# A scan over head groups written out on every engine, with parameters read in place and the B-C products copied by ScalarE

**Trace summary.** How to read it: one execution, slowest core, us unless ns; L and a number is a source line. 1 busy time by engine, 2 the same in 40 slices (tenths; PEclk the granted TensorE clock), 3 DMA queues, 4 the chain that set the end, 5 groups by cost and what they waited for, 6 DMA issues and landing times.

```text
span 1975.8 us, 30114 instructions
## 1 busy us (share of the span) xinstructions
PE 1839.7 (93%) x9452; PEld 1409.6 (71%) x9452; DVE 1400.2 (71%) x1972; ACT 1155.0 (58%) x2354; POOL 777.0 (39%) x693
## 2 busy tenths in 40 slices
PE   3899997999999999999999999999999999996777
PEld 2687875777777777777777777777777777774333
DVE  6644445788778686977786778778776877775655
ACT  3443345667676765757675767566756666572231
POOL 1830122346335524553363346335533562332211
PEclk9899998999999999999999999999999999998897
DMA  2233533344234423432342244234424342222001
GB/s 83 75 111 107 144 106 102 103 124 152 81 126 132 138 66 123 145 112 80 123 160 86 92 134 155 68 115 132 144 68 137 123 139 80 91 86 84 0 0 42
DMA packets 172626, 206.00 MB, mean 104 GB/s; under 512 B 11601, under 2 KB 116433, under 8 KB 172370
## 3 DMA queue, kind: packets, MB, share of 16 engines
q1 hardware_dynamic: 172498, 204.32, 33.0%
HBM read 200.35 MB, written 3.93 MB: 103 GB/s over the span
## 4 chain that ended last, share of the span: by engine, by line
PE 69%; issue 11%; DVE 9%; ACT 4%; POOL 4%; DMA 2%; SPq 1%; DVEq 0%; POOLq 0%; ACTq 0%
PE PS L1211 19%; PE PS L1265 15%; PE PS L1221 12%; PE PS L1254 7%; PE PS L1170 7%; PE PS L1179 3%; DVE acc L890 3%; PE PS L1232 2%; DMA csb<-cs_rows 2%; ACT acc L593 1%; DVE E L909 1%; POOL small L350 1%; POOL wx_lo L319 1%; DVE total L939 1%; POOL lstat L501 1%
## 5 line engine op out<-in xcount | busy, mean ns | idle before, releaser
L890 DVE SCALAR_TENSOR_TENSOR acc<-PS,par,acc 128x510 f32<-128x510 f32 (+2 forms) x480 | 356.1, 742 | 237.8 <-ACT acc L593 236.6
L615 ACT ACTIVATE E<-csb,gb 128x256 f32<-128x256 f32 (+1 forms) x1024 | 381.2, 449 | 89.0 <-PE PS L1254 78.2
L319 POOL TENSOR_TENSOR wo_lo<-wo_raw,wo_hi 128x512 fp32r<-128x512 f32 x128 | 164.3, 1284 | 503.1 <-ACT wo_hi L639 503.1
L1211 PE MATMUL PS<-xn_hi,wx_hi 128*128 128x512 f32 x640 | 269.1, 420 | 32.4 <-DVE acc L890 17.6
L909 DVE TENSOR_TENSOR E<-E,cbm 128x768 f32<-128x768 f32 x256 | 293.4, 1151 | 0.0
L1211 PE MATMUL PS<-xn_lo,wx_hi 128*128 128x512 f32 x640 | 253.5, 396 | 0.0
L1211 PE MATMUL PS<-xn_hi,wx_lo 128*128 128x512 f32 x640 | 252.7, 395 | 0.0
L599 ACT ACTIVATE thc<-acc 128x512 f32<-128x512 f32 x160 | 101.1, 632 | 206.4 <-DVE acc L890 206.4
L337 POOL TENSOR_TENSOR sqsum<-sqsum,sq 128x512 f32<-128x512 f32 x112 | 145.0, 1295 | 188.8 <-ACT sq L634 187.3
L1221 PE MATMUL PS<-xn_hi,wg_hi 128*128 128x512 f32 x512 | 211.2, 412 | 0.0
L1254 PE MATMUL PS<-E,xT 128*64 128x256 f32 (+1 forms) x2048 | 200.3, 334 | 8.3 <-DVE E L909 6.4
(11 more groups left out here) (171 smaller groups left out, 3387.5 us busy)
## 6 DMA issues: line engine op xcount, KB each, us to landing
csb<-cs_rows SPq DMA_DIRECT2D x128, 768.0 KB, 5.1
wo_raw<-out_wT_in SPq DMA_DIRECT2D x128, 256.0 KB, 2.7
wx_raw<-in_wT_in SPq DMA_DIRECT2D x80, 256.0 KB, 2.9
wg_raw<-in_wT_in SPq DMA_DIRECT2D x64, 256.0 KB, 2.9
xb_raw<-gate_wT_in SPq DMA_DIRECT2D x28, 256.0 KB, 3.0
xb_raw<-up_wT_in SPq DMA_DIRECT2D x28, 256.0 KB, 3.3
dw_raw<-down_wT_in SPq DMA_DIRECT2D x28, 256.0 KB, 2.6
total<-hid_in SPq DMA_DIRECT2D x2, 1024.0 KB, 6.5
```

Of the source, the lines that this page charges most:

```text
L319: nc.gpsimd.tensor_tensor(lo, value, hi.bitcast(F32), ALU.subtract).then_inc(done, 1)
L615: a = nc.scalar.activation(E[:, c % 2, b, h, ROWS[s]], csb[:, c % 2, h, b, ROWS[s]], ACT.Exp, bias=gb[:, p, 2 * b + s, 2 * c + h:2 * c + h ...
L890: nc.vector.scalar_tensor_tensor(out=dst, in0=by_batch(PS[:, BX, :])[:, :, 0:SEQ - k], scalar=tap_par(p, t, 3 - k), in1=dst, op0=ALU.mult, ...
L1211: a = mm(PS[:, BX, :], (wx_hi, wx_lo)[hw][:, t, k, :], (xn_hi, xn_lo)[hx][:, k, p * HALF:(p + 1) * HALF], start=k == 0 and n == 0, stop=k ...
```

**Old kernel.**

| | before |
|---|---|
| time, median of 3 | 1977.35 us |
| time of the profiled execution | 1977.62 us |
| its span | 1975.8 us |
| TensorE matmul busy | 1839.7 us (93%) |
| VectorE busy | 1400.2 us (71%) |
| ScalarE busy | 1155.0 us (58%) |
| GpSimd busy | 777.0 us (39%) |
| granted TensorE clock, mean | 0.975 |
| instructions | 30114 |

**Computes.**

```python
proj = hidden_states @ in_proj_w.T
gate, xBC, dt = jnp.split(proj, [INTER, INTER + CONV_DIM], axis=-1)   # INTER = 8192
conv = conv1d_depthwise_causal(xBC, conv_w, taps=4) + conv_b
xBC = silu(conv)
x, Bm, Cm = jnp.split(xBC, [INTER, INTER + NG * SS], axis=-1)         # NG = 8, SS = 128
# per head: cs = cumsum(dt * A)
scores = einsum('bclhn,bcshn->bchls', Cc, Bc) * where(tri, exp(cs_l - cs_s), 0)
Y = scores @ (x * dt) + (what the earlier chunk carries over) + x * D
yg = Y * silu(gate)
out = yg * rsqrt(mean(square(yg) over the group) + EPS) * norm_w
return out @ out_proj_w.T
```

**Patch.** The loop over the groups 1 to 6 becomes a Python loop on all five engines, so its 12 passes are written out with constants. The tiles `par` and `gb` and VectorE's copies into them go; every reader takes `par_all` and `bias_t` directly. The two copies of the B-C products from PSUM to `cbm`, in the third step of each pass, move from VectorE (between the taps) to ScalarE (between its first tap and its tanh).

```diff
-        tap_par = lambda p, t, k: par[:, p, 5 * ((t + CT) % XT) + k:5 * ((t + CT) % XT) + k + 1]
+        tap_par = lambda d, t, k: par_all[:, d // 2, 5 * ((t + CT) % XT) + k:5 * ((t + CT) % XT) + k + 1]
...
-            with sp.Fori(1, NG - 1) as g:
+            for g in range(1, NG - 1):
                 double(g, 0, 2 * g, False)
                 double(g, 1, 2 * g + 1, True)
...
-            with pool.Fori(1, NG - 1) as g:
+            for g in range(1, NG - 1):
...
+            def copy_cb(d, b):
+                act.wait_ge(S["cb_done"], 2 * d + b + 1)
+                at_least(act, S["sc_done"], 2 * CT * d)
+                nc.scalar.activation(cbm[:, b, :], PS[:, (BT, BY)[b], 0:SPAN], ACT.Copy).then_inc(S["cbm_ready"], 1)
...
-                if t == 0:
-                    act.wait_ge(S["par_ready"], 2 * (d + 1))
...
-                        a = nc.scalar.activation(E[:, c % 2, b, h, ROWS[s]], csb[:, c % 2, h, b, ROWS[s]], ACT.Exp, bias=gb[:, p, 2 * b + s, 2 * c + h:2 * c + h + 1])
+                        a = nc.scalar.activation(E[:, c % 2, b, h, ROWS[s]], csb[:, c % 2, h, b, ROWS[s]], ACT.Exp, bias=bias_t[:, 4 * (d % 2) + 2 * b + s, GH * (d // 2) + 2 * c + h:GH * (d // 2) + 2 * c + h + 1])
...
+                        if c == 0:
+                            copy_cb(d, 0)
+                            copy_cb(d, 1)
                         conv_tanh(d, q)
...
+            act.wait_ge(S["tab_step"], 3)
+            act.wait_ge(S["bias_ready"], 2)
             double(0, 0, 0, False)
             double(0, 1, 1, True)
-            with act.Fori(1, NG - 1) as g:
+            for g in range(1, NG - 1):
...
-            def parameters(g, p):
-
-                nc.vector.tensor_copy(par[:, p, :], par_all[:, bass.ds(g, 1), :].rearrange("p a n -> p (a n)")).then_inc(S["par_ready"], 1)
-                nc.vector.tensor_copy(gb[:, p], bias_t[:, 4 * p:4 * p + 4, bass.ds(g * GH, GH)]).then_inc(S["par_ready"], 1)
...
-            def copy_cb(d, b):
-                dve.wait_ge(S["cb_done"], 2 * d + b + 1)
-                nc.vector.tensor_copy(cbm[:, b, :], PS[:, (BT, BY)[b], 0:SPAN]).then_inc(S["cbm_ready"], 1)
...
                     elif c == 0:
-                        tap(p, d, q, 1)
-                        copy_cb(d, 0)
-                        tap(p, d, q, 2)
-                        copy_cb(d, 1)
-                        tap(p, d, q, 3)
+                        for n in (1, 2, 3):
+                            tap(d, q, n)
...
-                    if c == 4 and not last:
-                        parameters(g if p == 0 else g + 1, o)
...
-            with dve.Fori(1, NG - 1) as g:
+            for g in range(1, NG - 1):
...
-            with pe.Fori(1, NG - 1) as g:
+            for g in range(1, NG - 1):
                 double(g, 0, 2 * g)
                 double(g, 1, 2 * g + 1)
```

More of the change, by code:

```diff
@@ L90, in program @@
         par_all = sb("par_all", [128, NG, PAR])
-        par = sb("par", [128, 2, PAR])
-        gb = sb("gb", [128, 2, 4, GH])
         d_bc = sb("d_bc", [128, NH])
@@ L118, in program @@
             "xn_high xn_split nx_high nx_low ff_high ff_low h_high h_low "
-            "tab_step par_ready "
+            "tab_step "
             "x_done t_done g_done y_mm o_used cb_done rms_mm cs_seen cs_masked "
@@ L585, in _, with first_tap @@
             high_g(0, CT - 1)
-            def first_tap(p, d, t):
+            def copy_cb(d, b):
+                act.wait_ge(S["cb_done"], 2 * d + b + 1)
+                at_least(act, S["sc_done"], 2 * CT * d)
+                nc.scalar.activation(cbm[:, b, :], PS[:, (BT, BY)[b], 0:SPAN], ACT.Copy).then_inc(S["cbm_ready"], 1)
+            def first_tap(d, t):
                 act.wait_ge(S["x_done"], XT * d + t + 1)
                 at_least(act, S["silu_done"], XT * d + t - 1)
-                if t == 0:
-                    act.wait_ge(S["par_ready"], 2 * (d + 1))
-                nc.scalar.activation(acc[:, t % 2], by_batch(PS[:, BX, :]), ACT.Identity, bias=tap_par(p, t, 4),
-                                     scale=tap_par(p, t, 3)).then_inc(S["id_done"], 1)
+                nc.scalar.activation(acc[:, t % 2], by_batch(PS[:, BX, :]), ACT.Identity, bias=tap_par(d, t, 4),
+                                     scale=tap_par(d, t, 3)).then_inc(S["id_done"], 1)
             def conv_tanh(d, t):
@@ L604, in copy_xT, with decay @@
                 nc.scalar.activation(xT[:, c % 2], PS[:, BT, :].rearrange("p (s n) -> p s n", s=4), ACT.Copy).then_inc(S["xT_ready"], 1)
-            def decay(p, d, c, b):
+            def decay(d, c, b):
                 if b == 0:
@@ L610, in decay @@
                     at_least(act, S["y_mm"], CT * d + c - 1)
-                    if c == 0:
-                        act.wait_ge(S["par_ready"], 2 * (d + 1))
                 for h in range(2):
                     for s in range(2):
-                        a = nc.scalar.activation(E[:, c % 2, b, h, ROWS[s]], csb[:, c % 2, h, b, ROWS[s]], ACT.Exp, bias=gb[:, p, 2 * b + s, 2 * c + h:2 * c + h + 1])
+                        a = nc.scalar.activation(E[:, c % 2, b, h, ROWS[s]], csb[:, c % 2, h, b, ROWS[s]], ACT.Exp, bias=bias_t[:, 4 * (d % 2) + 2 * b + s, GH * (d // 2) + 2 * c + h:GH * (d // 2) + 2 * c + h + 1])
                 a.then_inc(S["exp_done"], 1)
@@ L621, in gate_tanh, with high_y @@
                 nc.scalar.activation(thg[:], PS[:, BG, :], ACT.Tanh, scale=0.5).then_inc(S["gth_done"], 1)
-            def high_y(p, d, c):
+            def high_y(d, c):
                 act.wait_ge(S["yg_done"], CT * d + c + 1)
                 at_least(act, S["o_used"], CT * d + c - 1)
-                nc.scalar.activation(yn_hi[:, c % 2], PS[:, BY, :], ACT.Identity, scale=par[:, p, 5 * XT + c:5 * XT + c + 1]).then_inc(S["hi_done"], 1)
+                nc.scalar.activation(yn_hi[:, c % 2], PS[:, BY, :], ACT.Identity, scale=par_all[:, d // 2, 5 * XT + c:5 * XT + c + 1]).then_inc(S["hi_done"], 1)
             def squares(d, c):
@@ L646, in double @@
                     if q < 2:
-                        decay(p, d, q, 0)
+                        decay(d, q, 0)
                         if after_first:
-                            high_y(1 - p, d - 1, CT - 2 + q)
+                            high_y(d - 1, CT - 2 + q)
                             squares(d - 1, CT - 2 + q)
-                        first_tap(p, d, q)
+                        first_tap(d, q)
                         if after_first and q == 0:
                             copy_xT(d - 1, CT - 1)
-                        decay(p, d, q, 1)
+                        decay(d, q, 1)
                         if q == 1:
@@ L661, in double @@
                         if c >= 2:
-                            decay(p, d, c, 0)
-                            high_y(p, d, c - 2)
+                            decay(d, c, 0)
+                            high_y(d, c - 2)
                             squares(d, c - 2)
-                        first_tap(p, d, q)
+                        first_tap(d, q)
                         if c >= 1:
@@ L668, in double @@
                         if c >= 2:
-                            decay(p, d, c, 1)
+                            decay(d, c, 1)
                         if c >= 1:
                             gate_tanh(d, c)
+                        if c == 0:
+                            copy_cb(d, 0)
+                            copy_cb(d, 1)
                         conv_tanh(d, q)
@@ L691, in _ @@
             for c in (CT - 2, CT - 1):
-                high_y(1, PAIRS - 1, c)
+                high_y(PAIRS - 1, c)
                 squares(PAIRS - 1, c)
@@ L876, in _, with tap @@
             ffn_half(1)
-            def parameters(g, p):
-                nc.vector.tensor_copy(par[:, p, :], par_all[:, bass.ds(g, 1), :].rearrange("p a n -> p (a n)")).then_inc(S["par_ready"], 1)
-                nc.vector.tensor_copy(gb[:, p], bias_t[:, 4 * p:4 * p + 4, bass.ds(g * GH, GH)]).then_inc(S["par_ready"], 1)
-            def tap(p, d, t, k):
+            def tap(d, t, k):
                 if k == 1:
@@ L889, in tap @@
                 dst = acc[:, t % 2, :, k:]
-                nc.vector.scalar_tensor_tensor(out=dst, in0=by_batch(PS[:, BX, :])[:, :, 0:SEQ - k], scalar=tap_par(p, t, 3 - k),
+                nc.vector.scalar_tensor_tensor(out=dst, in0=by_batch(PS[:, BX, :])[:, :, 0:SEQ - k], scalar=tap_par(d, t, 3 - k),
                                                in1=dst, op0=ALU.mult, op1=ALU.add).then_inc(S["conv_step"], 1)
@@ L913, in gate, with y_sum @@
                 nc.vector.scalar_tensor_tensor(out=sg[:, c % 2, :], in0=thg[:], scalar=1.0, in1=PS[:, BG, :], op0=ALU.add, op1=ALU.mult).then_inc(S["sg_ready"], 1)
-            def y_sum(p, d, c):
+            def y_sum(d, c):
                 dve.wait_ge(S["y_mm"], CT * d + c + 1)
-                w = par[:, p, 5 * XT + CT + c:5 * XT + CT + c + 1]
+                w = par_all[:, d // 2, 5 * XT + CT + c:5 * XT + CT + c + 1]
```

(64 more changed lines are left out.)

**After the run.** Faster: a run takes 1.2% less time than it did.

The changed kernel takes 1954.82 us, the median of four runs (1953.13 to 1955.5), against 1978.26 us for the kernel before in the same comparison: a ratio of 0.9881, 95% interval 0.9866 to 0.9896. The predicted 1955 us is met.

The account below looks back on a forecast made before the run. The prediction took TensorE to bound the scan where the change acts. From 1977.35 us it took 21.8 us for five jumps and 1 us for VectorE, giving 1954.6, say 1955 us, range 1949 to 1961 us.

Parts of the forecast that it names:

- The gap at the jump: On TensorE, at each of the group loop's five backward jumps: removing the jump gives back 2.66 us of issue gap.
- The slow clock behind it: On TensorE after each of the five jumps: 5 us at granted clock 0.66, so 1.70 us given back per jump.
- VectorE's shorter queue: VectorE sheds parameter copies (2.05 us per pair) and B-C copies (1.1 us); TensorE hardly waits for it, so 1 us counted.
- ScalarE's two added copies: Ahead of the convolution's tanh: two copies of about 0.6 us each should hide while VectorE is at the three taps.
- Reading parameters in place: VectorE loses two parameter copies, 2.05 us per pair; counted within the 1 us for all that VectorE sheds.
- The rival: Longer straight code delivered late: a jump-like gap in each of 12 written-out passes, about 2008 us; chance 0.03 slower by over 0.2%.

**Why the prediction was right.**

**The main cause.** The kernel got faster because TensorE's hardware loop over the groups is gone. Each of its five jumps back left TensorE idle, and after most of them its clock was low for some microseconds. With only the loops written out on all engines, and nothing else changed, the kernel took 1959.2 us against 1979.9 us for the kernel before in the same comparison: 20.7 us, where the whole change gave 23.4 us (1978.3 to 1954.8 us). With TensorE's loop alone written out it took 1964.3 us against the same 1979.9 us. With a loop put back on TensorE alone, the changed kernel went from 1954.8 to 1968.5 us (two comparisons), and its twelve passes grew by 16.9 us in the traces. The twelve passes are those that the loop held; a step is the time from the start of one input product on TensorE to the start of the next, ten in a pass.

**The gap at the jump.** The forecast took 2.66 us for each, from 13.3 us of idle time without a releaser in five pieces. The step that holds a jump was 12.60 to 13.33 us long and is 10.30 us now, 13.9 us less over the twelve passes. All of it came back when TensorE alone had a loop, and none remained when all other engines kept theirs. Here is one jump in TensorE's timeline before (start, length in us): the scores' matmuls end at 668.72 us, and the next group's first input matmul follows after 2.20 us.

```profile
667.20 1.52 PE L1254 MATMUL PS<-E,xT 128*64 128x256 f32 x16
670.92 0.49 PE L1211 MATMUL PS<-xn_hi,wx_hi 128*128 128x512 f32 x1 [2.20 <-issue]
```

The three microseconds from 668 to 671 us hold two packets of instructions, beside the data (packets, MB, share of 16 engines):

```profile
q1 hardware_dynamic: 236, 0.54, 66.7%
q14 instruction: 1, 0.01, 2.6%
q8 instruction: 1, 0.02, 2.5%
```

The packet of q8 is the one that goes with the jump. In the kernel before it starts between 668.2 and 668.8 us, as TensorE goes idle, and takes 1.2 us. One such packet starts within 0.5 us of the beginning of each of the five gaps, and of each of the five in the changed kernel with a loop put back on TensorE, where no packet of q14 starts in any gap. Each of the three kernels with a loop on TensorE moves 77 packets on q8, each of the five without it 66: eleven more for five jumps. So TensorE's jumps come with instructions being fetched again. The packet in the gap shown has landed more than a microsecond before the next matmul starts, and no run here separates the wait for code from other costs of a jump. The changed kernel has no gap of issue ahead of a matmul in the scan's 480 to 1680 us. The Trainium skill, "Runtime: NRT & Kernel Launch", section "Instruction fetch mechanics", says "Branching breaks sequential prefetch", with a fetch of the target page before execution goes on when the target of a taken branch lies outside the two pages at hand; the packets at the gaps agree. The Trainium skill, "Advanced Engine Details and Errata", section "Control Flow Timing", puts a compare-and-branch at about 108 ns; the gap here was at least 2.2 us, and for a jump over two passes of code the measurement decides.

**The slow clock behind it.** Right in kind, mis-sized. The forecast took 1.70 us behind each of the five, 8.5 us, from the one that it had looked at (granted clock 0.66 for 5 us, 1.00 later). Taking one as five was a guess. In the profiled execution it followed four of the five and cost 1.4 to 1.6 us each: 9.17, 9.27, 9.38 and 9.36 us for a first step that is 7.79 us otherwise, 6.0 us in all. It is not tied to a gap one to one: with only the B-C copies moved it followed three, with a loop on TensorE alone two. Nor does the length of the gap decide: in the kernel before a gap of 2.20 us had it and one of 2.89 us had not. It never came in the twelve passes of the five kernels in which TensorE's loop was written out. In these twelve passes the low clock thus came only with an idle stretch of over 2 us. With matmuls 0.43 us apart instead of 0.23 us, and a granted clock of 0.51 from 672.4 to 675.0 us, it is the lower of the two levels, 1.2 GHz.

**A term that the forecast lacked.** The first step of a pass that has no slow clock was 7.79 us at most before and is 7.65 us after, which gives 1.7 us over the twelve passes. It comes from the loops of the other engines: with those written out and a loop on TensorE alone such a step is 7.66 us at most, and with TensorE's loop alone written out it is 7.78 us or more.

**VectorE's shorter queue.** This step failed: the forecast gave all that is taken off VectorE 1 us, because TensorE hardly waits for it by the rows that were read. They left out six waits for taps, 3.2 us, which stood in the same list. And the copies of the B-C products stood between the taps that the tanh waits for, so it waited for them too. Moving them to ScalarE alone gave 1974.0 us against 1979.9 us, and in the traces 3.6 us come from one step in every second pass, 7.6 instead of 8.2 us, and 0.5 us from the step behind it. The way there is long, and no wait of TensorE names the copies. In the passes that load the next group's weights, ScalarE's tanh comes ahead of its rounding of a weight tile, GpSimd takes the low part of that tile, then the power for the output's scale, and only then does VectorE add the outputs that stand ahead of the next taps. Before, in order of time:

```profile
597.03 0.55 DVE L901 COPY cbm<-PS 128x384 f32<-128x384 f32 x1
...
598.15 0.55 DVE L901 COPY cbm<-PS 128x384 f32<-128x384 f32 x1
...
599.38 0.63 ACT L599 ACTIVATE thc<-acc 128x512 f32<-128x512 f32 x1 [3.05 <-DVE acc L890]
599.92 0.61 ACT L550 ACTIVATE wx_hi<-wx_raw 128x512 fp32r<-128x512 f32 x1
...
600.61 1.29 POOL L319 TENSOR_TENSOR wx_lo<-wx_raw,wx_hi 128x512 fp32r<-128x512 f32 x1 [3.47 <-ACT wx_hi L550]
600.65 0.16 DVE L933 TENSOR_SCALAR small<-PS 128x4 f32<-128x4 f32 x1
600.72 2.86 DVE L909 TENSOR_TENSOR E<-E,cbm 128x768 f32<-128x768 f32 x2
...
601.86 1.74 POOL L350 TENSOR_TENSOR small<-small 128x4 f32<-128x4 f32 x1
...
603.70 1.41 DVE L939 SCALAR_TENSOR_TENSOR total<-PS,small,total 128x512 f32<-128x512 f32 x2
```

and after the change:

```profile
596.77 1.12 ACT L588 ACTIVATE cbm<-PS 128x384 f32<-128x384 f32 x2
...
599.25 0.63 ACT L600 ACTIVATE thc<-acc 128x512 f32<-128x512 f32 x1 [1.36 <-DVE acc L889]
...
599.79 0.61 ACT L548 ACTIVATE wx_hi<-wx_raw 128x512 fp32r<-128x512 f32 x1
...
600.48 1.28 POOL L317 TENSOR_TENSOR wx_lo<-wx_raw,wx_hi 128x512 fp32r<-128x512 f32 x1 [2.35 <-ACT wx_hi L548]
...
600.96 0.17 DVE L928 TENSOR_SCALAR small<-PS 128x4 f32<-128x4 f32 x1 [0.35 <-PE PS L1262]
601.03 2.41 DVE L904 TENSOR_TENSOR E<-E,cbm 128x768 f32<-128x768 f32 x2
...
601.72 1.74 POOL L348 TENSOR_TENSOR small<-small 128x4 f32<-128x4 f32 x1
...
603.56 1.41 DVE L934 SCALAR_TENSOR_TENSOR total<-PS,small,total 128x512 f32<-128x512 f32 x2
```

From the mean square to the first output sum it was 603.70 - 600.65 = 3.05 us and is 603.56 - 600.96 = 2.60 us: the tanh comes 0.44 us earlier against the mean square. Against the start of the fourth input product (600.24 and 600.78 us) the first sum comes at 3.46 us before and 2.78 us after, the taps behind it move with it, and TensorE's 0.5 us waits for them are gone.

Two things end together just ahead of the first sum: the power (601.86 + 1.74 = 603.60 us) and VectorE's own two score products (600.72 + 2.86 = 603.58 us). The pair takes 1.8 us in the passes in which GpSimd works on no weight tile at that time, 2.86 us before and 2.41 us after where it overlaps the low part. So VectorE's products lengthen as well, the more they overlap it, and whether they or the power hold the sums is not separated. Either way it is the low part, and the tanh ahead of it, that sets the time.

**ScalarE's two added copies** were forecast to hide behind the taps, and did: they take 1.12 us together, and no step of the twelve passes is longer than before by more than 0.05 us.

**Reading parameters in place** was part of that 1 us, and is small: with the tiles and the copies into them put back the twelve passes are 1.5 us longer in the traces, and the kernel took 1954.84 us against 1954.82 us (two comparisons), no difference that the time shows.

**The rival**, straight code that can't be delivered in time, had 2008 us. It did not come: TensorE has not one gap of issue from 480 to 1680 us.

**The sum** of 21.8 + 1 us met the measured 23.4 us so closely by luck: its errors cancel. The twelve passes gave 26.8 us in the profiled executions, 4.0 more than forecast: the slow clock gave 2.5 us less, but the gaps, the first steps, the B-C copies and the tiles gave more. Outside them 4.7 us went the other way, 3.9 us of it in the last stretch with the same work at a clock of 0.81 instead of 0.85. Over eight kernels that stretch took 199.9 to 203.8 us with no order by edit, so it is not shown to be a cost of the change.

**What to carry to other kernels.**

Where TensorE is the bound and its work is dense, look for short "issue" gaps at regular distances: if their number is that of a hardware loop's jumps, writing that loop out on TensorE is worth the gaps, and the microseconds of slow clock behind them. A loop with few rounds and a long body is cheap to write out, as here with six rounds of two passes each: it moved no more packets of instructions than the loop did. Read every row of the bound engine's waits, small ones too, and measure one step of the pipeline from start to start, round by round: the 0.6 us in every second pass showed at once there, and as six waits of 0.5 us in the list.

**What the runs showed that I had not expected.**

The slow clock does not follow every gap of over 2 us: four of five, three of five and two of five gaps had it in three kernels, at 1.4 to 1.6 us each. What decides is open; the length of the gap does not.

The loops of the other engines, whose jumps TensorE never waited for by name, cost 3.2 us over twelve passes once TensorE's own was gone: 94.98 us of first steps against 91.82 us. One of the five longest of these steps stands behind no jump. How much of the 3.2 us is the jumps and how much the register arithmetic for waits was not tried.

The steady step (the seventh to the tenth of a pass, without those that hold a jump) is 10.33 us in all four kernels profiled with the parameter tiles (and in the one before), and 10.30 us in all three without them, though VectorE's copies into the tiles come only once in a pass. What links the two was not looked into.
